# Laying out the DRAM copy of split q and k so that a read-back is one run of 48 rows

## What was changed

The DRAM tensor goes from (slot, parity, channel, pair) to (slot, channel, parity, pair). The head that shares a K column with head h was its neighbour (h and h+1); now it is h+8. In DRAM a read-back was 6 slots x 8 channels with two strides; it is now 48 rows with one stride. The rows keep their 4 KB, the writes their 1 KB. The four heads of group g are now 2g, 2g+1, 2g+8 and 2g+9, and the rows of Wo are permuted on load to match. In `scaled`, q and k are stored as (channel, head) with all 16 heads innermost, and the product with the norm's factor is one instruction of 512 elements instead of two of 256.

```diff
+def head(g, j):
+    return HP * (j // 2) + GH // 2 * g + j % 2
...
-        places = k.parts_dram[s].rearrange("j e d (h t) -> (e d h) j t", t=S)[:, PLACES[s][j], :]
+        places = k.parts_dram[s].rearrange("j d e (h t) -> (d e h) j t", t=S)[:, PLACES[s][j], :]
...
                 sp.dma_start(rows.rearrange("p h t -> p (h t)"),
-                             k.parts_dram[s, :, e, :, half * pairs * S:(half + 1) * pairs * S])\
+                             k.parts_dram[s, :, :, e, half * pairs * S:(half + 1) * pairs * S].rearrange("j d x -> (j d) x"))\
...
-                h, t = n // NT, n % NT
-                pe.matmul(k.bank(f % 2), k.Q[h % 2][0:PRODUCTS, h // 2, t * P:(t + 1) * P], k.K[0:PRODUCTS, h // 2, :],
+                h, t = head(n // GROUP_TILES, n // NT % GH), n % NT
+                pe.matmul(k.bank(f % 2), k.Q[h // HP][0:PRODUCTS, h % HP, t * P:(t + 1) * P], k.K[0:PRODUCTS, h % HP, :],
...
-    pe_order = out.rearrange("p t (e h) -> p t h e", h=HP)
+    pe_order = out.rearrange("p t (d h) -> p t h d", h=H)
...
-        prod = [k.rot[:, s, n, :].rearrange("p (t h e) -> p t h e", h=HP, e=8) for n in range(4)]
-        halves = out.rearrange("p t (e two h) -> p t two h e", two=2, h=HP)
+        prod = [k.rot[:, s, n, :].rearrange("p (t h d) -> p t h d", t=NT, h=H) for n in range(4)]
+        halves = out.rearrange("p t (d two h) -> p t two h d", two=2, h=H)
...
-    g = out.rearrange("p t (two e h) -> p t two e h", two=2, h=HP)
-    r = k.rs[:, :].rearrange("p (t s h two) -> p t s two h", t=NT, s=2, two=2)[:, :, s]
-    for two in range(2):
-        last = eng.tensor_tensor(g[:, :, two], g[:, :, two], r[:, :, two:two + 1, :].broadcast_to((P, NT, D, HP)),
-                                 ALU.mult)
+    g = out.rearrange("p t (d h) -> p t d h", h=H)
+    r = k.rs[:, :].rearrange("p (t s a h) -> p t s a h", t=NT, s=2, a=1)[:, :, s].broadcast_to((P, NT, D, H))
+    last = eng.tensor_tensor(g, g, r, ALU.mult)
...
-    k.parts_dram = nc.dram_tensor(f"parts{b}", (2, SLOTS, 2, D, HP * S), BF16).ap()
+    k.parts_dram = nc.dram_tensor(f"parts{b}", (2, SLOTS, D, 2, HP * S), BF16).ap()
```

More of the change, by code:

```diff
@@ L295, in max_bank @@
     return MAX_FILLS.index((name, n)) % 2
+def head(g, j):
+    return HP * (j // 2) + GH // 2 * g + j % 2
 def unit(u):
-    return 4 * (u // 16) + u % 4, u // 4 % 4
+    return head(u // GROUP_TILES, u % GH), u // GH % NT
 def exp_at(u):
@@ L408, in scores @@
             pe.wait_ge(k.probs.sem, k.probs.at(l, n - CORE_BANKS + 1))
-        pe.matmul(k.core_bank(n % CORE_BANKS), k.K[0:ROWS, h // 2, kt * P:(kt + 1) * P], k.Q[h % 2][0:ROWS, h // 2, :],
+        pe.matmul(k.core_bank(n % CORE_BANKS), k.K[0:ROWS, h % HP, kt * P:(kt + 1) * P], k.Q[h // HP][0:ROWS, h % HP, :],
                   start=True, stop=True).then_inc(k.sc_full.sem, 1)
@@ L431, in values @@
         for j in range(4):
-            last = pe.matmul(k.bank(2)[32 * j:32 * j + VW, :], k.vx[:, kt, 4 * g + j, :], k.pr[:, (u + j) % PROBS, :],
+            last = pe.matmul(k.bank(2)[32 * j:32 * j + VW, :], k.vx[:, kt, head(g, j), :], k.pr[:, (u + j) % PROBS, :],
                              start=(kt == 0), stop=(kt == NT - 1), tile_position=(0, 32 * j))
@@ L545, in scaled @@
     else:
-        gg = a.gains[:, s:s + 1, :].broadcast_to((P, NT, C)).rearrange("p t (h e) -> p t h e", h=HP)
-        last = eng.tensor_tensor(pe_order, src.rearrange("p t (h e) -> p t h e", h=HP), gg, ALU.mult)
+        gg = a.gains[:, s:s + 1, :].broadcast_to((P, NT, C)).rearrange("p t (h d) -> p t h d", h=H)
+        last = eng.tensor_tensor(pe_order, src.rearrange("p t (h d) -> p t h d", h=H), gg, ALU.mult)
     if not a.normed:
@@ L619, in maxima @@
             dve.wait_ge(k.max_full.sem, k.max_full.at(l, n + 1))
-            h, t = n // NT, n % NT
-            g, place = h // GH, h % 2 * GH // 2 + h % GH // 2
+            g, place, t = n // GROUP_TILES, n // NT % GH, n % NT
             dve.tensor_reduce(k.nm[:, t, g, place:place + 1], k.bank(max_bank("scores", n)), AX_X, ALU.max)\
@@ L1631, in laid_out, with by_group @@
     t = {}
+    grouped = [head(g, j) for g in range(GROUPS) for j in range(GH)]
+    def by_group(rows):
+        return rows.reshape(H, D, C)[grouped].reshape(C, C)
     t["a_wqkv"] = np.concatenate([a["L0_attn_a_w" + s].T for s in "qkv"], axis=1)
-    t["a_wo"] = a["L0_attn_a_wo"].T
+    t["a_wo"] = by_group(a["L0_attn_a_wo"].T)
     t["a_qg"], t["a_kg"] = a["L0_attn_a_q_norm_w"], a["L0_attn_a_k_norm_w"]
@@ L1636, in laid_out @@
     t["b_wqkv"], t["b_bqkv"] = a["L0_attn_b_W_qkv"], a["L0_attn_b_b_qkv"]
-    t["b_wo"], t["b_bo"] = a["L0_attn_b_W_proj"], a["L0_attn_b_b_proj"]
+    t["b_wo"], t["b_bo"] = by_group(a["L0_attn_b_W_proj"]), a["L0_attn_b_b_proj"]
     t["b_qg"], t["b_kg"] = a["L0_attn_b_qn_w"], a["L0_attn_b_kn_w"]
@@ L1640, in laid_out @@
     t["c_bqkv"] = a["L1_attn_b_qkv_b"].reshape(H, 3, D).transpose(1, 0, 2).reshape(3 * C)
-    t["c_wo"], t["c_bo"], t["c_mask"] = a["L1_attn_b_fc_w"].T, a["L1_attn_b_fc_b"], a["L1_attn_b_head_mask"]
+    t["c_wo"], t["c_bo"], t["c_mask"] = by_group(a["L1_attn_b_fc_w"].T), a["L1_attn_b_fc_b"], a["L1_attn_b_head_mask"]
     t["f_wfc"], t["f_wproj"] = a["L0_ffn_W_fc"].T, a["L0_ffn_W_proj"].T
```

## What the kernel has to compute

```
q, k, v = split(x @ Wqkv)          # (B, 512, 16 heads, 8)
q, k = rms_norm(q), rms_norm(k)    # two of the three attentions
q, k = rope(q), rope(k)            # the first only
attn = softmax(q @ k.T / sqrt(8))  # per head, 512 x 512
out  = (attn @ v).reshape(B, 512, 128) @ Wo
```

## Baseline

| | |
|---|---|
| median of 3 runs | 778.39 us (778.23 to 787.07) |
| profiled execution, span of its slowest core | 780.4 us |
| PE busy | 564.3 us (72%) |
| DVE busy | 577.4 us (74%) |
| ACT busy | 364.5 us (47%) |
| POOL busy | 144.1 us (18%) |
| chain of work that ended last | PE 40%, DVE 30%, issue 10%, DMA 9%, ACT 5%, SPq 4%, POOL 2% |
| DMA share over the span | 9.7% on the queue of the kernel's own transfers |

### Its profile

The page is one execution under the profiler, slowest core; times in us unless marked ns, Lnnn a source line. Parts: engine busy times, 40 slices in busy tenths (PEclk is TensorE's granted clock), DMA queues, the critical chain, the costliest instruction groups (busy, mean ns, idle before and its releaser), DMA issues.

```text
span 780.4 us, 8376 instructions; the slowest of 8 cores (769.1 to 780.4 us)
## 1 busy us (share of the span) xinstructions
PE 564.3 (72%) x2755; PEld 246.6 (32%) x2755; DVE 577.4 (74%) x1121; ACT 364.5 (47%) x649; POOL 144.1 (18%) x151
## 2 busy tenths in 40 slices
PE   3149687889943797798987767386357897999675
PEld 1102122324320532232333545165224322232235
DVE  5858993768485989487747968998758884774496
ACT  2104554566731265456677522642120564667431
POOL 4600550000120011000003531344310110000111
PEclk9556989999986889899999998679666898999887
DMA  5320022000032001300000000000030022000000
GB/s 133 81 81 1 1 83 80 2 2 1 1 95 95 0 2 48 115 2 2 1 1 1 1 0 1 0 1 0 21 121 22 1 83 81 2 1 1 1 0 28
DMA packets 21340, 23.28 MB, mean 30 GB/s; under 512 B 4528, under 2 KB 18864, under 8 KB 21296
## 3 DMA queue, kind: packets, MB, share of 16 engines
q1 hardware_dynamic: 21296, 22.74, 9.7%
HBM read 12.57 MB, written 9.96 MB: 29 GB/s over the span
## 4 chain that ended last, share of the span: by engine, by line
PE 40%; DVE 30%; issue 10%; DMA 9%; ACT 5%; SPq 4%; POOL 2%; DVEq 0%; ACTq 0%; POOLq 0%
PE ps L432 9%; PE ps L390 8%; DVE nm L622 8%; PE ps_core L409 8%; DMA K<-parts 5%; DVE work L898 2%; SPq L338 2%; DVE work L206 2%; DMA parts<-work 2%; PE ps L363 2%; PE ps L676 2%; ACT work L511 2%; DMA Q<-maxT 1%; POOL work L865 1%; PE ps L685 1%
## 5 line engine op out<-in xcount | busy, mean ns | idle before, releaser
L622 DVE TENSOR_REDUCE nm<-ps 128x1 f32<-128x512 f32 x384 | 250.8, 684 | 109.4 <-PE ps L390 107.3
L511 ACT ACTIVATE work<-ps_core 128x512 f32<-128x512 f32 x384 | 215.5, 596 | 135.7 <-PE ps_core L409 133.8
L390 PE MATMUL ps<-K,Q 112*128 112x512 bf16 x384 | 165.4, 436 | 81.0 <-DMA K<-parts 47.0
L409 PE MATMUL ps_core<-Q,K 114*128 114x512 bf16 x384 | 151.4, 404 | 14.3 <-ACT work L511 9.7
L432 PE MATMUL ps<-work,vx 128*16 128x512 f32 x768 | 106.1, 626 | 2.1 <-ACT work L511 1.9
L390 PEld LDWEIGHTS ps<-K,Q 112*128 112x128 bf16 x384 | 38.0, 100 | 174.5 <-DVE nm L622 105.7
L196 POOL TENSOR_SCALAR ln_var<-ln_mv 128x4 f32<-128x4 f32 x22 | 4.8, 218 | 424.1 <-DVE ln_mv L188 353.3
L409 PEld LDWEIGHTS ps_core<-Q,K 114*128 114x128 bf16 x384 | 36.6, 99 | 118.4 <-ACT work L511 80.2
L904 DVE TENSOR_TENSOR_SCAN work<-work 128x512 f32<-128x512 f32 x32 | 53.5, 1672 | 0.9
L865 POOL TENSOR_TENSOR work<-work 128x512 f32<-128x512 f32 x32 | 40.6, 1268 | 45.1 <-DVE work L904 45.1
L776 PE MATMUL ps<-work,s_sel 96*128 96x512 bf16 x64 | 23.6, 444 | 27.5 <-DVE work L898 21.2
(11 more groups left out here) (180 smaller groups left out, 764.2 us busy)
## 6 DMA issues: line engine op xcount, KB each, us to landing
parts<-work SPq DMA_DIRECT2D x12, 384.0 KB, 3.4
Q<-parts SPq DMA_DIRECT2D x24, 192.0 KB
K<-parts SPq DMA_DIRECT2D x24, 192.0 KB
parts<-work SPq DMA_DIRECT2D x12, 256.0 KB, 3.3
parts<-work SPq DMA_DIRECT2D x12, 128.0 KB, 2.4
Q<-maxT SPq DMA_DIRECT2D x96, 2.0 KB
x<-in_x SPq DMA_DIRECT2D x2, 256.0 KB, 5.2
out<-x SPq DMA_DIRECT2D x2, 256.0 KB, 2.3
```

Source lines behind the costliest of these rows:

```text
L390: pe.matmul(k.bank(f % 2), k.Q[h % 2][0:PRODUCTS, h // 2, t * P:(t + 1) * P], k.K[0:PRODUCTS, h // 2, :], start=True, stop=True).then_inc( ...
L409: pe.matmul(k.core_bank(n % CORE_BANKS), k.K[0:ROWS, h // 2, kt * P:(kt + 1) * P], k.Q[h % 2][0:ROWS, h // 2, :], start=True, stop=True).t ...
L511: act.activation(k.pr[:, u % PROBS, :], k.core_bank(u % CORE_BANKS), ACT.Exp, scale=SOFTMAX_SCALE)\
L622: dve.tensor_reduce(k.nm[:, t, g, place:place + 1], k.bank(max_bank("scores", n)), AX_X, ALU.max)\
```

## Forecast, written ahead of the run

The kernel was taken as bound by the read-back, six waits for K, 47.0 us in all. Landing 25 us and issue 3 us made 28 us off, 26 us after returns: 752 us, range 743 to 764.

## Timing with the edit

New time over old: 0.969, so faster.

The changed kernel takes 0.969 of the time before (95% interval 0.964 to 0.973). Its median is 757.6 us (754.75 to 764.26, 5 runs) against 781.37 us for the kernel before, run beside it (778.23 to 787.07, 5 runs). The profiled execution has a span of 753.0 us, where the one before had 780.4 us.

The account below looks back on a forecast made before the run.

Parts of the forecast that it names:

- the cause: Read-back of K: DMA share 0.35 means 6 engines of 16, one per slot; 48 rows in one dimension use all 16.
- the shorter landing: Read-back of half 0: stretch of 7.5 us shrinks to about 3.3 us, 4.2 us per attention, six times, 25 us.
- the cheaper issue: Read-back issue, 0.69 to 0.73 us, becomes as short as a write's 0.37: 6 us, counted at half, 3 us.
- the sum: All terms of the forecast together: 28 us off, of which 26 us remain after some returns.
- the read-back's own rate per engine: Read-back on 16 engines: 117/0.35 = 334 GB/s, so the 786 KB of half 0 need 2.4 us.
- The merged multiplication: Product with the norm's factor: saves well under 1 us each time, other VectorE strides may cost as much; counted zero.
- the other batch element's work and the maxima that follow: Other batch's work fills two or three waits and VectorE's maxima follow anyway: some returns, 26 us of 28 remain.

## Looking back

### Why the prediction was right, and where it was not

The forecast was 752 us with a range of 743 to 764, and 757.6 us were measured. The direction and the cause held. That the size held too is in part luck: the shorter landing was worth less than half of its term, while the cheaper issue was worth twice its term and two effects that the sum left out added some 8 us.

- **The cause.** The first score product of each attention waits for half 0, four read-backs of 192 KB. The prediction read a DMA share of 0.35 during the read-backs as 6 engines of 16, one for each slot in the outer dimension, and said that 48 rows of one stride would go to all 16. That is the main cause of the gain. With the two strides put back alone, the kernel took 776.4 and 777.1 us (0.992 of the time before, where the changed kernel has 0.969): the share in the landing window was 0.36 again and the 480 extra completion packets (one small packet for each engine and read-back) were gone. With 8 in the outer dimension there were 96 extra packets, K landed 6.6 us after its issue in the mean (6 engines 7.5, 16 engines 5.4), and the time, 764.6 and 765.7 us, lay between the two.
- **The page on this.** The Trainium skill, "DMA: Bandwidth & Descriptors", section "Why a DMA increments its semaphore by 16 and not by 1", states that a DMA issued from SyncE takes the largest number of engines up to 16 that divides the slowest dimension of both sides. By that rule, 6 and 48 rows give 6 engines, 8 and 48 give 8, and 48 and 48 give 16. The trace agrees: 21296, 21392 and 21776 packets on the queue are 0, 2 and 10 more for each of 48 read-backs.
- **The step that was off most: the size of the landing.** The prediction let the 786 KB of half 0 move at "the read-back's own rate per engine", 334 GB/s with all 16, and so shortened 7.5 us to 3.3 us, 25 us for six attentions. Even its own terms do not give that: 2.4 us for the bytes and the least latency of 1.7 us make 4.1 us. Where the chain of work ran through the landing it took 5.4 us in the mean instead of 7.5, at 204 GB/s and a share of 0.87. Over all six attentions and eight cores, the time behind the last issue fell from 6.7 to 5.0 us each, 10.6 us in all (40.4 less 29.7, before rounding). The rate per engine was about the same at 8 engines (145 GB/s at 0.41) and fell at 16, to 234 GB/s for a full share. The row of the write spoke of it ahead of the run: 231 GB/s at a share of 1.06, 218 for a full share, was the better measure for 16 engines than 334. With the four read-backs of half 1 (the other heads) held back until half 0 had landed, K landed after 4.7 us: 0.7 of the missing 2.1 us were half 1's transfers. Even without them the share was 0.67 over the stretch, so the engines do not all work to the end. What holds each engine back when 16 work, on all eight cores at about the same time, stays open; no run here had one core working alone.
- **The issue.** A single stride was to make it as short as a write's 0.37 us, 6 us in all, counted at half, 3 us. It went down to 0.42 us from 0.69 (K) and 0.73 us (Q), and the four issues of half 0 took 12.8 us over six attentions instead of 19.0: 6.1 us before rounding, the full term. The same section of the Trainium skill states that the issuing engine itself writes the rest of the 16 completions where fewer engines take part. The trace agrees: for twelve read-backs their semaphore was raised 84 times with 6 engines, 108 times with 8 and 192 times with 16, which is 7, 9 and 16 times for each. The issues of 0.69 us with 6 engines, 0.64 with 8 and 0.42 with 16 go along with that, though they do not separate it from the second stride.
- **The merged multiplication.** It was set to zero and is worth 3.7 us: with two instructions, VectorE's second one ran into GpSimd's selection and the pair took 4.70 us instead of 0.85. From the first to the last score product for the maxima, the first attention took 69.5 us before and 65.7 after, and 69.1 us with two instructions put back. That kernel took 761.3 us instead of 754.8, by the ratios 3.3 us more, which the noise of the times does not separate from nothing. The row was to be had before the run: VectorE's mean was 1142 ns for 256 elements, where GpSimd's was 863 ns and VectorE itself took 605 ns for 256 elements in the rotation.
- **The rows of the maxima.** The sum had no term for what queues behind the read-backs. In the second and the fourth attention the rows of the maxima of the attention before are issued behind all eight read-backs. They landed, and their product began, 6.8 and 6.6 us after their last issue before the change and 3.1 and 2.9 us after it; with the two strides put back it was 6.9 and 6.6 us, with 8 in the outer dimension 5.3 and 4.3 us (cores 0 to 3). What this brought the path is read from the time between the first score product for the maxima and the first of the second score products, those that read such rows, in these two attentions: 24.7 and 24.0 us before, 22.5 and 21.7 us after, 4.5 us in all. It was not set apart by a run of its own.
- **The sum.** From the first issue to the first score product 16.8 us (59.3 less 42.6, before rounding), the merged multiplication 3.7 us, the rows of the maxima 4.5 us: 25.0 us, of 26.2 us in the mean of the eight cores of the profiled executions and 24.5 us by the ratio (0.0314 of 781 us). With the strides put back alone the same mean rose by 21.5 us, of which some 17 us lay between issue and first score product and some 4 us in the rows of the maxima. PE's busy time moves with the waits, 564.4 us with them long and 553.9 us with them short, for the same 2755 matmuls, and the mean granted clock of the profiled cores before and after was 0.856 and 0.873; how much of the parts above is the clock was not isolated.
- **What did not come back.** The prediction took 2 us off for the other batch element's work and the maxima that follow. The lead over the kernel before grew in every one of the six attentions, so next to nothing of it was given back.

### What to carry to other kernels

Where engines stand still for a DMA, look at the DMA share of that window. A share far under 1 for as long as the transfer lasts can mean that it runs on few engines: look at the size of the outer dimension of its access pattern (6, 8 and 48 gave 6, 8 and 16 engines here) and count the small packets. A layout in DRAM in which the rows merge into one dimension cost the writes nothing here (0.37 and 0.38 us of issue). Ask too what is issued behind the transfer, as it comes sooner as well. Size the gain by a transfer of the same kernel that already runs on all 16 engines, not by the rate per engine of the narrow one. And look in the timeline for a VectorE instruction that lasts several times what its twin does: a GpSimd instruction of 4 us that started between two short ones cost the second one nearly its whole length.

### What the runs showed of the hardware that was not expected

- The rate did not grow in proportion to the number of engines: 117 GB/s with 6 (share 0.35), 139 to 145 with 8 (0.41 to 0.44), 187 to 205 with 16 (0.87 to 0.92), each read on one core while all eight ran the same program. From 8 to 16 engines the rate grew by some 40% and not twofold, and each packet took longer: from 6 engines to 16 the queue's share of the span rose from 9.7% to 12.5% for the same bytes.
- The number of engines of each DMA can be counted in the page of the profile: the packets under 512 B were 4528, 4624 and 5008 with 6, 8 and 16 engines for 48 read-backs. Each read-back raised its semaphore 7, 9 and 16 times.
- VectorE's multiplication of two SBUF operands was held up by GpSimd's selection on s_sel: a 256-element instruction that met it ended just after it, after about 4 us. A VectorE instruction with an operand in PSUM was not: beside the selections the row maxima took 0.68 us each in the changed kernel and a subtraction from PSUM 0.68 us, as elsewhere. The Trainium skill, "SBUF — State Buffer", section "SBUF: two separate sides", describes the port pair that the two engines share as an exclusive lock for the whole instruction, where the loser fully blocks. The trace agrees: 4.70 us for the pair with the selection of 4.02 us in between, in the kernel before and in the run with two instructions again, and 0.85 us for the merged one that began 0.26 us ahead of the selection. By the profile that one still overlapped the selection for 0.59 us, and the two selections took 8.26 instead of 7.99 us; spans on GpSimd are rough.
